# Redrawn order lists, split table and step order in a two-layer perceiver kernel

### What is the reference?

```python
# x: (32, 64, 512), ctx: (32, 128, 512); layer norm (ln) without gain
x = x + cross(ln(x), ctx)     # L0: 16 heads of 96, 4 key/value heads, keys = ctx and the 64 latents
x = x + attn(ln(x))           # L0: 32 heads of 16, causal, biases
x = x + ffn(ln(x))            # L0: relu(x@up)**2 @ down + latent expert * sum(top2(gate)), then layer norm
x = x + cross(ln(x), ctx)     # L1: 32 heads of 128, 4 key/value heads
x = x + attn(ln(x))           # L1: 32 heads of 16, 8 key/value heads, rotary, causal
xq = fake_quant8(rms_norm(ln(x)));  wq = ternary(W)
x = x + ln(x) + gelu(xq @ wq.T + b)   # L1: the last stage returns its own input plus gelu
```

### What was edited?

Only text that orders work is changed. In a unit of the first cross-attention the step `o` moves to the front and `p` to the end; in the second, `n`, `q` and `sm` move up. BESIDE0, BESIDE1 and GIVEN0 bring some projections earlier or later. START runs both layer norms ahead of the first weight pieces and gives the unread matmuls another place. FIRST and SECOND have their tokens in another order; of their `busy` tokens (9 matmuls in all) one of 1 matmul is left. In SPLITS, of the 136 pieces that are used, ScalarE makes the high half of 62 (58 before), VectorE of 74 (78 before); GpSimd makes the low half of 91 (98 before), VectorE of 45 (38 before).

```diff
--- before.py
+++ after.py
@@ -286,44 +286,44 @@
 
 ASKED0 = "q/1.2 | | q/2.0 | q/2.1"
 ASKED1 = "q/1.0 q/1.1 | q/1.2 q/1.3 | q/1.4 | q/1.5 | q/1.6 | q/1.7 | | "
-GIVEN0 = "| 0 1 | 2 | 3"
+GIVEN0 = "0 | 1 | 2 | 3"
 GIVEN1 = "| | 0 | 1 | 2 | 3 | 4 5 | 6 7"
-BESIDE0 = "vc/0 vl/0 | vc/1 kc/1 | vl/1 q/1.0 | q/1.1 | vc/2 vc/3 | kc/2 | kl/1"
-BESIDE1 = "vc/3 | kc/1 | kc/2 | | | vl/1 | | | | kc/3"
-
-STEPS0 = "n+2 o te+1 t+1 s+3 sm+3 ph+2 pl+2 q q ev ev pe+1 p+1 sx+3"
-STEPS1 = "t+1 n+2 s+3 te+1 ev sm+3 pl+2 ph+2 sx+3 o q p+1 q ev pe+1"
+BESIDE0 = "kc/1 vc/1 | vc/0 vl/0 | vl/1 q/1.0 | q/1.1 | vc/2 vc/3 | kc/2 | kl/1"
+BESIDE1 = "| kc/1 vl/1 | vc/3 kc/2 | | | | | | kc/3 |"
+
+STEPS0 = "o t+1 n+2 te+1 s+3 sm+3 ph+2 pl+2 q q ev ev pe+1 sx+3 p+1"
+STEPS1 = "n+2 q t+1 sm+3 s+3 ev te+1 ph+2 pl+2 o q p+1 sx+3 ev pe+1"
 
 
 
 WHOLE = "wq0_0 wo0_2 wq0_3 wq0_1 wq0_2"
 
 SPLITS = """
-wo0_1=ddaD wq0_1=ADdd wq0_2=aDAD wo0_0=daad wo0_3=adda wo0_2=aDAa wq0_3=AaAd a0_wq=dAdd wk1=adad a0_wk=dAdA a0_wv=aDaD wv1=aada a0_wo=Addd up0=dADA
-fe=Addd up1=ddad fc2=DdaA down0=adAD down1=dAAA wq1_00=addd wq1_10=aadA wq1_01=AaDd wq1_20=AdAd wo1_00=DdDD wq1_11=aadA wq1_21=daAa wo1_01=dAAD
-wq1_30=addd wo1_10=dddd wq1_31=Adad wo1_11=dADa wo1_20=dada wo1_21=dAdd wo1_30=dAdd wo1_31=dddd a1_wkv=adDa a1_wq=dada a1_wo=Daad
+wo0_1=ddda wq0_1=DdaA wq0_2=daaA wo0_0=dAad wo0_3=adda wo0_2=aaAA wq0_3=AdDa a0_wq=dDdd wk1=ddad a0_wk=dDaD a0_wv=aDDd wv1=adda a0_wo=aaAd up0=aAAd
+fe=aada up1=ddaa fc2=dDdA down0=ddaD down1=aAAd wq1_00=dddD wq1_10=AadA wq1_01=Ddad wq1_20=AdAA wo1_00=AdDa wq1_11=aAdA wq1_21=ADaA wo1_01=aADd
+wq1_30=addA wo1_10=DaAd wq1_31=ddad wo1_11=adda wo1_20=DDdd wo1_21=DdAd wo1_30=aAdd wo1_31=addd a1_wkv=AAaA a1_wq=AaDd a1_wo=DaaD
 """
 START = """
-stat/0 xn/0 xt/0 stat/1 wk0/3.act.pool wk0/0.act.pool ev xn/1 wk0/1.act.pool ctx/0.act.dve wk0/2.act.dve ctx/1.act.dve warm0/2 ctx/2.act.dve warm0/12
-xt/1 ctx/3.act.pool kc/0 ev kl/0 wv0/2.act.pool ev q/0 ev wq0_0 wv0/0.act.pool q/2 ev wv0/1.act.dve q/1 ev wv0/3.act.dve ev
+xt/0 stat/0 xn/0 stat/1 xn/1 ev wk0/3.act.pool wk0/0.act.pool warm0/12 wk0/1.act.pool wk0/2.act.dve ctx/0.act.dve xt/1 ctx/1.act.dve ctx/2.act.dve
+ctx/3.act.pool ev kc/0 ev kl/0 warm0/2 ev q/0 wv0/2.act.pool q/1 ev wv0/0.act.pool wv0/1.act.dve ev q/2 wq0_0 ev wv0/3.act.dve
 """
 FIRST = """
-o/2.0.01 o/2.3.01 ev o/2.2.01 | o/2.1.01 ev | o/3.1.0 o/3.0.0 | add1/0 stat1/0 o/3.3.0 | o/3.2.0 o/3.0.1 o/3.1.1 o/3.3.1 add1/1 o/3.2.1 xt1/0 xn1/0
-stat1/1 sq/0 ev xn1/1 nm/0 sk/0 xt1/1 ev as/0 as/2 sq/1 am/0 ad/0 ev sk/1 ev ad/1 ax/0 am/1 am/2 ev sv/0 ad/2 ax/1 an/0 am/3 nm/1 ax/2 an/1 ax/3 an/2
-am/4 at/0 nm/2 nm/3 an/3 as/4 ax/4 ad/3 sv/1 ev am/5 ax/5 at/1 ev at/2 ad/4 ad/5 an/4 as/6 am/6 ev busy/2 at/3 nm/4 ad/6 ev ev am/7 nm/5 nm/6 an/5 ev
-ev nm/7 an/6 ev ap/0 ad/7 ax/6 ax/7 an/7 at/4 ap/1 ev ev ev ev at/5 at/6 ao/0 ev vc/0 stat2/0 ev ev xn2/0 at/7 vc/1 ap/2 ap/3 ev ev xt2/0 ev ev ao/1
-ev up0/0 f/0 ev h0/0 stat2/1 ev ev up1/0 ev xn2/1 ev e/0 ev ev g/0 h1/0 ev xt2/1 ev routed/0 ev ev fc2/0 f/1 ev up0/1 ev ev up1/1 e/1 h0/1 ev ev
-down/0 h1/1 y/0 ev g/1 ev yx/0 down/1 stat3/0 routed/1 xn3/0 ev fc2/1 xt3/0 ev kc/0 vl/0 y/1 yx/1 ev stat3/1 ev xn3/1 ev vc/2 xt3/1 ev ev ev kl/0 ev
-kl/1 ev
+ev o/2.2.01 | o/2.3.01 ev | o/3.1.0 ev o/2.0.01 o/3.0.0 o/2.1.01 | add1/0 stat1/0 o/3.2.0 o/3.3.0 o/3.3.1 o/3.1.1 o/3.0.1 ev add1/1 xn1/0 o/3.2.1
+xt1/0 sq/0 stat1/1 ev xn1/1 sk/0 ev ev nm/0 xt1/1 ev | as/0 as/2 ev ev sq/1 am/0 ad/0 sk/1 ev ad/1 am/1 sv/0 ax/0 ad/2 ev ax/1 am/2 ax/2 an/0 ax/3
+an/1 nm/1 am/3 nm/2 ev ad/3 as/4 an/2 at/0 nm/3 am/4 an/3 ev am/5 ax/4 sv/1 ev ad/4 at/1 ax/5 ad/5 at/2 as/6 nm/4 ev at/3 ev an/4 ev ev ad/6 ad/7 nm/5
+am/6 am/7 nm/6 ev an/5 ax/6 ev nm/7 at/4 ap/0 an/6 ev ap/1 ev ev ax/7 an/7 at/5 at/6 ev ao/0 ev at/7 ap/2 ev ev ev stat2/0 xn2/0 ev vc/1 ap/3 xt2/0 ev
+ev ev ev vc/0 up0/0 ev ao/1 f/0 up1/0 h0/0 stat2/1 ev xn2/1 ev ev e/0 ev h1/0 ev ev ev ev xt2/1 g/0 ev ev ev fc2/0 ev ev f/1 routed/0 ev up0/1 ev ev
+ev up1/1 e/1 down/0 h0/1 ev h1/1 ev y/0 g/1 ev down/1 routed/1 yx/0 stat3/0 xn3/0 fc2/1 ev ev ev xt3/0 kc/0 vl/0 y/1 yx/1 ev stat3/1 ev vc/2 xt3/1
+xn3/1 ev ev ev ev ev kl/1 kl/0
 """
 SECOND = """
-o/2.3.0 o/2.0.01 | o/2.2.01 o/2.6.1 | o/2.7.0 o/2.1.01 | ev o/2.4.0 ev o/2.6.0 o/3.1.0 o/3.0.0 o/2.5.0 | o/3.2.0 o/3.3.0 o/3.6.0 busy/2 o/3.5.0
-o/3.7.0 ev o/3.4.0 ev o/2.7.1 add4/0 | o/2.4.1 | o/2.3.1 stat4/0 o/2.5.1 xn4/0 | xt4/0 o/3.2.1 o/3.1.1 wmag o/3.0.1 ev ev o/3.5.1 o/3.3.1 wsum sk/0
-o/3.4.1 ev o/3.7.1 add4/1 o/3.6.1 wscale sq/0 wclamp ev stat4/1 ev busy/1 | ev xn4/1 rk/0 xt4/1 rq/0 sq/1 mk/0 ev mq/0 ev ev am/0 sk/1 as/0 am/1 rk/1
-wtern ev ad/0 ax/0 rq/1 ad/1 nm/0 ev ev am/2 nm/1 an/0 as/2 mk/1 ax/1 am/3 ad/2 an/1 ev mq/1 ax/2 ev nm/2 sv/0 ad/3 ax/3 an/2 busy/1 sv/1 as/4 ax/4
-at/0 an/3 am/4 at/1 nm/3 ax/5 ad/4 am/5 as/6 an/4 ev am/6 busy/2 ad/5 at/2 ev at/3 an/5 ev ad/6 am/7 ap/0 ev nm/4 at/4 ap/1 ev nm/5 ax/6 ax/7 ad/7 ev
-an/6 nm/6 nm/7 ev at/5 ev ev an/7 ao/0 ev stat5/0 at/6 at/7 ap/2 ap/3 ev ev ev z/0 ao/1 zs/0 quant/0 qt/0 ev stat5/1 ev z/1 y1/0 ev zs/1 gelu/0 busy/1
-quant/1 qt/1 ev y1/1 ev y1b/1 ev ev gelu/1 gelub/1
+o/2.2.01 o/2.3.0 | o/2.7.0 o/2.0.01 o/2.7.1 | o/2.1.01 ev o/2.5.0 ev ev ev | o/3.0.0 o/2.6.0 | o/3.7.0 o/2.4.0 o/3.6.0 o/2.3.1 ev | o/2.6.1 o/3.4.0
+o/3.5.0 o/3.3.0 ev add4/0 o/3.1.0 o/3.2.0 ev | stat4/0 xn4/0 o/2.5.1 | wmag o/2.4.1 ev ev xt4/0 o/3.0.1 o/3.7.1 o/3.3.1 o/3.1.1 wsum ev o/3.5.1
+o/3.2.1 | ev o/3.6.1 add4/1 ev stat4/1 o/3.4.1 sq/0 wscale ev xn4/1 sk/0 ev ev ev rk/0 ev xt4/1 rq/0 wclamp sq/1 mk/0 ev mq/0 sk/1 ev busy/1 am/0 as/0
+wtern ev rk/1 am/1 ev rq/1 ax/0 ev mk/1 nm/0 ad/0 ad/1 an/0 am/2 ev am/3 ax/1 mq/1 as/2 ax/2 ax/3 an/1 ad/2 ev nm/1 ev ev at/0 ev ev ad/3 sv/0 ax/4
+as/4 an/2 nm/2 at/1 nm/3 an/3 am/4 ad/4 am/5 ev ad/5 ev as/6 an/4 ax/5 am/6 ev at/2 an/5 at/3 sv/1 at/4 ev ev ax/6 ad/6 am/7 ap/0 ap/1 ev nm/4 ad/7 ev
+an/6 ax/7 nm/5 nm/6 ev at/5 ev ev nm/7 ev an/7 ev ao/0 ev ev at/6 at/7 ap/2 stat5/0 ap/3 ev ev ev z/0 zs/0 quant/0 ao/1 qt/0 y1/0 stat5/1 ev z/1 qt/1
+zs/1 quant/1 y1/1 y1b/1 gelu/0 ev ev gelu/1 ev gelub/1 ev ev
 """
 
 
```

### What does the profiler show before the change?

How to read it: one execution, slowest core, us unless ns; L and a number is a source line. 1 busy time by engine, 2 the same in 40 slices (tenths; PEclk the granted TensorE clock), 3 DMA queues, 4 the chain that set the end, 5 groups by cost and what they waited for, 6 DMA issues and landing times.

```text
span 468.8 us, 10630 instructions; the slowest of 8 cores (463.9 to 468.8 us)
## 1 busy us (share of the span) xinstructions
PE 393.8 (84%) x3489; PEld 266.5 (57%) x3489; DVE 298.5 (64%) x680; ACT 269.3 (57%) x677; POOL 154.3 (33%) x151
## 2 busy tenths in 40 slices
PE   4669889998568899779968898889999998977963
PEld 2345667764366545467447586577687665654631
DVE  4653767667645685375657576668677655767765
ACT  1446988886323435353244589877788686443531
POOL 2400451063540375421512121107336415302331
PEclk9898999999977999899989999989999999989995
DMA  7419705324240032222222322222523222000001
GB/s 216 139 40 286 191 1 199 141 96 175 90 159 1 22 115 92 91 91 92 89 90 68 115 92 92 89 91 92 180 92 135 93 92 90 1 1 1 3 1 45
DMA packets 8132, 44.43 MB, mean 95 GB/s; under 512 B 1040, under 2 KB 1424, under 8 KB 3984
## 3 DMA queue, kind: packets, MB, share of 16 engines
q1 hardware_dynamic: 8080, 43.77, 28.0%
HBM read 43.24 MB, written 0.52 MB: 93 GB/s over the span
## 4 chain that ended last, share of the span: by engine, by line
PE 54%; DVE 17%; ACT 14%; issue 10%; DMA 2%; POOL 1%; DVEq 1%; SPq 0%; ACTq 0%; POOLq 0%
PE banks L1325 35%; PE banks L1420 3%; ACT area L992 3%; PE banks L1442 2%; PE banks L1520 2%; DVE area L1150 2%; PE banks L1454 2%; DVE ring L1114 2%; DMA stage<-w_wk 2%; ACT area L1014 2%; PE banks L1469 1%; ACT area L999 1%; PE banks L1512 1%; ACT halves L1008 1%; DVE halves L1165 1%
## 5 line engine op out<-in xcount | busy, mean ns | idle before, releaser
L952 POOL TENSOR_TENSOR ring<-stage,ring 128x512 bf16<-128x512 f32 (+4 forms) x95 | 107.7, 1146 | 209.6 <-DVE ring L1114 125.2
L1325 PE MATMUL banks<-xT,ring 128*128 128x128 bf16 (+1 forms) x972 | 87.4, 250 | 5.4 <-DVE xT L1150 2.2
L1325 PEld LDWEIGHTS banks<-xT,ring 128*128 128x128 bf16 x972 | 75.5, 102 | 17.1 <-issue 9.6
L1325 PE MATMUL banks<-ring,area 128*128 128x512 bf16 (+1 forms) x324 | 77.2, 384 | 2.3 <-DVE area L1150 2.3
L992 ACT ACTIVATE area<-banks 128x256 bf16<-128x256 f32 (+5 forms) x100 | 42.1, 422 | 32.6 <-PE banks L1325 23.4
L1325 PEld LDWEIGHTS banks<-ring,area 128*128 128x128 bf16 (+1 forms) x324 | 31.3, 99 | 34.7 <-issue 5.3
L1165 DVE SCALAR_TENSOR_TENSOR halves<-area,small,halves 128x192 bf16<-128x192 f32 x96 | 38.6, 442 | 19.4 <-ACT halves L1008 19.2
L1150 DVE TENSOR_TENSOR area<-banks,area 128x256 bf16<-128x256 f32 (+3 forms) x76 | 33.0, 435 | 27.4 <-ACT area L992 16.6
L1014 ACT ACTIVATE area<-banks 128x768 bf16<-128x768 bf16 x48 | 38.9, 810 | 11.7 <-PE banks L1442 11.6
L1008 ACT ACTIVATE halves<-area,small 128x192 bf16<-128x192 f32 x96 | 38.3, 449 | 7.1 <-DVE small L1161 6.8
L999 ACT ACTIVATE area<-banks,small 128x192 f32<-128x192 f32 x96 | 38.9, 410 | 3.9 <-DVE small L1157 3.8
(11 more groups left out here) (171 smaller groups left out, 643.2 us busy)
## 6 DMA issues: line engine op xcount, KB each, us to landing
stage<-w_wq SPq DMA_DIRECT2D x8, 1024.0 KB, 4.8
stage<-w_wo SPq DMA_DIRECT2D x8, 1024.0 KB, 4.7
ring<-w_wq SPq DMA_DIRECT2D x4, 768.0 KB, 10.5
stage<-w_wo SPq DMA_DIRECT2D x3, 768.0 KB, 18.1
stage<-w_a_wq SPq DMA_DIRECT2D x2, 1024.0 KB, 7.0
stage<-w_a_wo SPq DMA_DIRECT2D x2, 1024.0 KB, 4.8
stage<-w_up SPq DMA_DIRECT2D x2, 1024.0 KB, 4.7
stage<-w_down SPq DMA_DIRECT2D x2, 1024.0 KB, 4.7
```

The costliest lines, as they stand in the source:

```text
L952: pool.tensor_tensor(split(j.c, LO, j.cols), staged(j.c, j.cols), split(j.c, HI, j.cols), ALU.subtract).then_inc(sm["lo_pool"], 1)
L1325: mm = pe.matmul(ps, stat(s), mov(m), start=first and n == 0, stop=last and n == 2, skip_group_check=True)
```

### What were the times without the change?

| what | value |
| --- | --- |
| median of 3 runs | 468.49 us (467.82 to 470.79) |
| the profiled execution's own time | 470.83 us |
| its span, slowest core | 468.8 us |
| spans of the 8 cores | 463.9 to 468.8 us |
| mean granted TensorE clock of the cores | 0.950 to 0.959 |
| busy share: PE, DVE, ACT, POOL | 84%, 64%, 57%, 33% |
| chain that ended last | PE 54%, DVE 17%, ACT 14%, issue 10%, DMA 2% |

### Faster or slower?

The kernel now needs 3.3% less time.

The kernel after takes 453.00 and 454.33 us against a median of 468.66 us (467.82 to 470.79) for the kernel before: a ratio of 0.9673, with an interval of 0.9613 to 0.9733. That is 3.3% faster. In the other four timed executions of it two or four of the eight cores showed a granted clock of 0.90 to 0.91 where the others had about 0.96; these took 468.8 to 470.5 us and are left out, as are such executions of the kernels further down.

A forecast was written before the change was run, and what follows sets the result against it. TensorE was taken to bound the kernel, with only idle time at seams to return: 1.5 us opening, 1.5 first cross-attention, 1.5 of the 10.5 us seam, 1 later seams and tail; 5.5 us, giving 463 us, range 450 to 475.

The forecast's parts named there:

- the opening: First 40 us of the kernel: 14.4 us of TensorE idle time, of which the new order returns 1.5 us.
- the seam behind it: 120 to 150 us, after the first cross-attention: 10.5 us idle, clock down to 0.78; 1.5 us returned.
- 1 later: Seams after the 120 to 150 us one, and the tail: 1 us returned.
- full stretches stay full: Second cross-attention: TensorE busy 29.49 of 30 us at full clock, so a new order returns next to nothing.
- almost as it was: Within units: the step lists leave each engine's cyclic order nearly unchanged, so full stretches stay full.
- the layer norm wait of 5.8 us: Ahead of the first self-attention: mostly stays, as the second tile's addition precedes the first tile's normalization on VectorE.
- A lighter ScalarE: First cross-attention: about 5 casts of 595 ns leave ScalarE, about 3 us of its work; 1.5 us gained.
- The way to a slower kernel: In-order lists meet new waits, seams lose 1 to 2 us, 0.78 clock spreads: about 476 us; slower by over 1%: 0.24.
- relief of GpSimd and ScalarE: Split table: 7 pieces of 1146 ns leave GpSimd, about 8 us; about 5 casts leave ScalarE's first cross-attention, about 3 us.

### Why the direction was right and the size wrong

The forecast was 463 us, a gain of 5.5 us: 1.5 in the opening, 1.5 in the first cross-attention, 1.5 at the seam behind it, 1 later, and next to nothing from inside the second cross-attention. The kernel gained about 15 us.

**Main cause.** Engines that walk one list in order stand still when the head of their list waits, and the redrawn lists put other ready work there. This paid in two places. In the second cross-attention (152.1 to 144.7 us, of which about 1.8 us are 8 output matmuls that only moved behind its end) it is the order of steps within a unit: with only that one string put back into the kernel after, this stage takes 160.0 us and the kernel 466.5 to 468.7 us, the time of before. Put into the kernel before together with the new places of the projections, the string gave 4.1 us; the string by itself was not tried there, so the 15.3 us that it costs when put back hold for a kernel in which all else is new. Between the first cross-attention and the third layer norm (68.0 to 60.9 us) it is the order of the closing list, 4.3 us alone, with the split table's 2.0 us alone. Here too part is moved work: a product of 12 matmuls, 2.75 us, went into the feed-forward, which became 1.5 us longer, so that the two stages together gained 5.6 us.

**The step that failed: the second cross-attention is full, "full stretches stay full", so it returns next to nothing.** It rested on one window of 30 us, where TensorE is busy 29.49. The stage is 150 us long. From its first softmax maximum on, the kernel before has these two parts, the first 12 of its 32 units and the other 20 (columns: length, then busy us and instructions of PE, PEld, DVE, ACT, POOL, granted clock, DMA share, GB/s):

```profile
262.00:314.80 52.80, 45.38 (x379) 33.64 (x377) 33.26 (x87) 43.69 (x122) 10.31 (x9) 0.97 0.26 90
314.80:391.20 76.40, 75.20 (x624) 54.57 (x623) 52.45 (x143) 59.55 (x175) 33.19 (x29) 1.00 0.32 109
```

and in the kernel after:

```profile
252.90:301.90 49.00, 43.83 (x382) 33.09 (x380) 36.36 (x88) 43.07 (x122) 9.70 (x9) 1.00 0.22 80
301.90:376.00 74.10, 73.04 (x614) 53.41 (x612) 54.88 (x138) 60.77 (x178) 26.59 (x24) 1.00 0.34 119
```

Idle in the first part were 52.80 - 45.38 = 7.4 us, in the second 1.2 us; the window that was read lay in the second. After, the first part idles 5.2 us and keeps its clock; it is 3.8 us shorter. The second part still idles 1.1 us: full it was and full it stayed, and its 2.3 us are for the most part the 8 matmuls that moved behind it.

**The step beside it: the step lists leave each engine's order in a unit "almost as it was", so nothing changes.** Almost is not enough, because the place of one matmul group in the cycle decides what it hides. The string has two places for a projection, and most of the units that run a projection run only one, which takes the first place. Before, that was between the scores and the values, so the transposes of the next unit came straight after the values and met low halves that VectorE had not finished. A stretch of TensorE in the kernel before:

```profile
305.41 0.27 PE L1458 MATMUL banks<-area,vl 128*128 128x256 bf16 x1
306.98 0.52 PE L1442 MATMUL banks<-consts_sb,halves 128*128 128x128 bf16 x6 [1.29 <-DVE halves L1165]
307.34 0.76 PE L1325 MATMUL banks<-k1T,area 128*128 128x192 bf16 x6
307.89 2.77 PE L1325 MATMUL banks<-xT,ring 128*128 128x256 bf16 x12
```

and VectorE's low halves there, which had themselves waited for ScalarE's high halves:

```profile
306.09 0.75 DVE L1165 SCALAR_TENSOR_TENSOR halves<-area,small,halves 128x192 bf16<-128x192 f32 x2 [0.54 <-ACT halves L1008]
```

The same steps in the kernel after:

```profile
295.09 0.27 PE L1458 MATMUL banks<-area,vl 128*128 128x256 bf16 x1
295.20 1.47 PE L1325 MATMUL banks<-xT,ring 128*128 128x256 bf16 x12
296.51 0.52 PE L1442 MATMUL banks<-consts_sb,halves 128*128 128x128 bf16 x6
```

Now the projection (12 matmuls, 1.47 us) stands ahead of the transposes and covers the wait. With TensorE in that new order and VectorE and ScalarE in their old ones, the stage took 151.5 us. So against 160.0 with the old string and 144.7 with the new one, 8.5 us come from TensorE's order and 6.8 us from the softmax maximum and the evacuations standing elsewhere on the other two engines. The split holds for this order of the two steps; the other one was not tried.

The waits of TensorE in this stage, first of the kernel before, then of the kernel after:

```profile
PE banks L1442 <- DVE halves L1165: 4.9, 7, 1.6
...
PE banks L1325 <- DVE area L1150: 1.3, 3, 0.5
PE banks L1454 <- ACT area L1014: 1.0, 1, 1.0
```

```profile
PE banks L1454 <- ACT area L1014: 2.2, 4, 0.6
PE banks L1442 <- DVE halves L1165: 2.0, 5, 0.9
```

The wait for low halves fell from 4.9 to 2.0 us; a part came back as waits of the values for the copied transposes, 1.0 to 2.2 us. And the first of the two stretches of TensorE above shows a second price: the projection at 307.89 takes 2.77 us, not 1.47. Idle times of 0.99 and 1.29 us stood close together, and then the granted clock fell to its lower level, 1.2 GHz, as the windows of the kernel before show (by their clock column the fall costs about 1.7 us):

```profile
304.00:306.00 2.00, 0.71 (x5) 0.42 (x5) 1.54 (x5) 1.65 (x5) 0.00 (x0) 1.00 0.04 8
306.00:308.00 2.00, 1.02 (x13) 1.04 (x14) 1.34 (x3) 1.98 (x7) 0.00 (x0) 0.94 0.00 0
308.00:310.00 2.00, 2.00 (x11) 1.42 (x10) 1.46 (x6) 1.81 (x6) 0.00 (x0) 0.50 0.00 0
310.00:312.00 2.00, 2.00 (x15) 1.59 (x13) 1.61 (x4) 0.96 (x5) 0.00 (x0) 0.71 0.00 0
```

All cores of the kernel before have this fall, and none of the kernel after has one among these units; what stays in both is a fall ahead of them, at the start of the stage (0.74 from 232 to 236 us in the kernel after). The kernel with the step string put back has one to three among the units, on its core 7 two, near 303 and 368 us. The Trainium skill, "TensorE: Matmul & The Clock Gate", section "A second HAM failure mode: psum-queue depth-cycling", tells of a kernel in which frequent short idles between groups of matmuls made the clock swing between its levels, so that throughput suffered though a matmul's median duration looked right. These rows agree in so far as the idles ahead of this fall were short; they show one fall and no swinging.

**The step that failed at the seam: the layer norm wait of 5.8 us mostly stays, because the addition of the second tile still stands ahead of the first tile's normalization.** The addition did stay ahead, but that was not what the wait consisted of. VectorE between the two in the kernel before, and in the kernel after:

```profile
124.93 0.15 DVE L1131 TENSOR_SCALAR small<-small 128x1 f32<-128x1 f32 x1
125.04 0.43 DVE L1114 CAST wv<-stage 128x512 bf16<-128x512 f32 x1
125.38 0.68 DVE L1117 TENSOR_TENSOR ring<-stage,ring 128x512 bf16<-128x512 f32 x1
125.98 2.67 DVE L1114 CAST ring<-stage 128x512 bf16<-128x512 f32 x2
128.57 0.68 DVE L1175 TENSOR_TENSOR X<-banks,X 128x512 f32<-128x512 f32 x1
129.17 0.77 DVE L1114 CAST ring<-stage 128x512 bf16<-128x512 f32 x1
129.87 1.37 DVE L1141 TENSOR_SCALAR xn<-X,small 128x512 f32<-128x512 f32 x1
```

```profile
122.95 0.15 DVE L1131 TENSOR_SCALAR small<-small 128x1 f32<-128x1 f32 x1 [0.27 <-DVE small L1129]
123.02 0.42 DVE L1114 CAST wv<-stage 128x512 bf16<-128x512 f32 x1
123.36 0.69 DVE L1117 TENSOR_TENSOR ring<-stage,ring 128x512 bf16<-128x512 f32 x1
123.96 0.68 DVE L1175 TENSOR_TENSOR X<-banks,X 128x512 f32<-128x512 f32 x1
124.56 0.78 DVE L1141 TENSOR_SCALAR xn<-X,small 128x512 f32<-128x512 f32 x1
```

From the variance to the normalization it takes 4.94 us before and 1.61 us after. Before, four weight casts stand in between, after, one; two of the three that are gone took 1.33 us each. The new table, alone, took those two away (TensorE's wait 5.84 to 3.4 us); the new list, alone, moved the normalization ahead of the third (5.84 to 4.5 us); both together left 2.08 us.

**The smaller terms.** The opening was to give 1.5 us and gave 0.4. A lighter ScalarE was to give 1.5 us in the first cross-attention; the stage took 87.1 us before and 88.0 after, where the cores of one kernel differ by 2 us, so nothing came of it. The stretch after the second cross-attention gave 1.6 us while it took over the 8 matmuls, so about 3.4 us, and 1 us had been forecast for it and other seams. The way to a slower kernel was priced at 476 us, but a second loss of 10.5 us on 468.5 would be 479; no seam lost so much.

**The table and the orders fit each other.** The new table alone made the kernel 0.85% slower (0.62 to 1.09%), most of it in the second cross-attention, 156.1 us against 152.1, where it gives VectorE 26 weight subtractions instead of 19 and TensorE waits 7.5 us instead of 4.9 for low halves; that the one brings the other is argued, not shown. Beside the new orders it gains: with the old table put back the kernel takes 456.96 us instead of 453.0 to 454.3, and the wait for low halves is 2.5 us instead of 2.0. The forecast priced the table as relief of GpSimd and ScalarE, and had no term for what it puts on VectorE. What the opening, the last list and the first stage's step string do by themselves was not tried, so the 3.4 us behind the second cross-attention have no shown cause.

### What carries over to other kernels?

Read every stretch of a stage before you call it full: here 30 us at 98% busy stood beside 53 us at 86%. When engines walk fixed lists, look at what TensorE does between a product and the next step that needs VectorE's or ScalarE's answer, and put an independent matmul group exactly there; here the same group one step earlier, ahead of the values, left a wait of 1.29 us open. When you compare a stage of two kernels, check that the same work lies between the two cuts. A table of who does which piece and an order of steps should be judged together, since a table that loses beside one order can gain beside another.

### What did the hardware show?

A VectorE cast of a 128x512 weight piece from f32 to bf16 takes 0.42 us, but 1.33 us each in the pair at 125.98 us of the kernel before. GpSimd's subtractions ran without a gap at that time:

```profile
125.84 2.52 POOL L952 TENSOR_TENSOR wv<-stage,wv 128x512 bf16<-128x512 f32 x2
128.33 3.93 POOL L952 TENSOR_TENSOR ring<-stage,ring 128x512 bf16<-128x512 f32 x3
```

Each lasts about 1.3 us, so the casts went at GpSimd's pace, and so did the normalization at 129.87 us, 1.37 us against a median of 0.55 us over the ten of them. The Trainium skill, "SBUF — State Buffer", section "SBUF: two separate sides", says that GpSimd shares a pair of ports with those VectorE operations that run in a two-port mode or have two inputs in SBUF, under an exclusive lock held for a whole instruction, and that the other blocks until it is free; these durations agree. So does the addition at 128.57 us, which reads one of its operands from PSUM: beside GpSimd's subtractions it took 0.68 us and not 1.3. In this kernel the price of a GpSimd subtraction is therefore also paid on VectorE, where a cast or a normalization stands on the path.
